# Layer 0: the FIR filters in one block with the routing, v laid out by channel on chip

## The chip, the cores and the metric

The kernel runs on one core of one Trainium2 chip. The metric is device time in microseconds (us) of one execution, median of three runs, lower is better. Five engines have queues of their own: TensorE (PE, matmuls), VectorE (DVE), ScalarE (ACT), GpSimd (POOL) and SyncE (SP, which issues DMAs here). They meet only through semaphores. Everything is float32.

## The reference, cut to what matters

Two transformer-like layers on 16 sequences of 512 tokens with 128 channels. Layer 0 is a delta-rule attention with four heads of 32 channels, two depthwise FIR filters over v, and a mixture of eight experts (two per token). The part at stake:

```python
v = silu(short_conv(xn @ v_proj_w.T, v_conv_w)).reshape(b, l, h, dv)
fir_s = fir_conv(v, fir_short_w)    # 7 taps, one filter per channel, causal
fir_l = fir_conv(v, fir_long_w)     # 31 taps
branches = jnp.stack([fir_s, fir_l, delta_out, v], axis=-2)
# experts: the two highest of 8 router logits of each token, softmax over the two
```

## The kernel before

The program is a row of phases. Each phase is a block of its own: SP clears the phase's semaphores, all engines meet, they work, they meet again. No instruction of a phase starts before the phase ahead has ended on all engines.

`phase_project` works through 8 pairs of sequences: layernorm, projections to q, k, v, short convolutions on VectorE (L296), gates, router logits. VectorE transposes the results in 32x32 blocks into `head` (L312, L316): partition = position in a chunk plus 32 times the head, free axis = part (q, k, v, gates), chunk of 32 tokens, channel. SP stores `head` to DRAM. GpSimd computes 1/sqrt of the variances (`roots`, L246 and L248) that the layernorm of the next pair waits for, and issues DMAs that zero the 10 MB of slots of the experts, three ahead of the loop and one per turn.

`phase_route`, layer 0, finds each token's two experts and their places in the slots. It is a chain of some 65 VectorE instructions, with two counts on TensorE (`psC`, `psN`: four matmuls of 512 columns) and one Exp on ScalarE in it. Its SP queue loads 2 MB of Toeplitz rows `toep` and reads v of all 16 sequences back from DRAM into `v_all` (partition, sequence, chunk, channel).

`phase_fir` runs over the 32 channels d of a head. A 31-tap filter over chunks of 32 is two 32x32 matrices (this chunk and the one before) per head and filter. For each d the four heads' blocks are copied into a block-diagonal 128x128 matrix `diag` (L479: GpSimd one head, ScalarE one, VectorE two), TensorE multiplies it with channel d of all sequences and chunks (256 columns, then 240 for the chunk before; L557 and L558, for two filters), and ScalarE and VectorE each copy one filter's 256 columns from PSUM to `fir` (L506, L528). `diag` and PSUM have two buffers. A float32 matmul shows as two MATMUL records in the profile, each with a weight load (PEld).

`phase_delta` follows and reads `fir`.

Of the kernel before, what the change touches and what calls it, by code (L numbers as in the profile page):

```python
# [12 lines left out]
P = 128  # L13
# [97 lines left out]
def quad(q):  # L111
    return slice(C * q, C * q + C)


def phase_project(nc, dram, keep):


    with ExitStack() as ctx:
# [60 lines left out]
        head_stored = sem2("head_stored")  # L179
        dve_own = signals.own("dve_own")  # L180
# [4 lines left out]
        pool_passed = signals.one("pool_passed")  # L185
# [3 lines left out]
        def _(sp):  # L189
# [28 lines left out]
            next_x(0)  # L218
            with sp.Fori(0, PAIRS - 2) as i:
                next_x(i + 1)  # L220
                for b in range(2):
                    store_head(b, i)
# [9 lines left out]
        @block.gpsimd  # L232
        def _(pool):
            def wait(signal, value):

                pool.wait_ge(signal, value)
                pool.sem_inc(pool_passed, 1)

            own = Chain(pool, pool_own)
            nc.gpsimd.memset(power[:], -0.5).then_inc(power_set, 1)  # L240
            nc.gpsimd.memset(zeros[:], 0.0).then_inc(zeroed, 1)

            def roots(i):
                for b in range(2):
                    wait(ln_stats[b], START + i + 1)
                    own.link(nc.gpsimd.tensor_scalar(var[b][:], moments[b][:, :, 1], EPS, None, ALU.add))  # L246

                    nc.gpsimd.tensor_tensor(rstd[b][:], var[b][:], power[:], ALU.pow).then_inc(rstd_ready[b], 1)  # L248
                own.restart()

            pool.wait_ge(power_set, START + 1)
            roots(0)
            pool.wait_ge(zeroed, START + 1)


            flat = dram["slots0"].rearrange("(g p r) d -> g p (r d)", p=P, r=2048 // D)
            for g in range(ZEROS - (PAIRS - 1)):
                pool.dma_start(flat[g], zeros[:]).then_inc(slots_zeroed, 16)
            with pool.Fori(1, PAIRS) as i:
                roots(i)  # L260
                pool.dma_start(flat[bass.ds(i + (ZEROS - PAIRS), 1)].rearrange("a p r -> p (a r)"), zeros[:]
                               ).then_inc(slots_zeroed, 16)
            pool.wait_ge(slots_zeroed, 16 * ZEROS)

        @block.vector
        def _(dve):
# [39 lines left out]
            def to_head(i, b):  # L306


                dve.wait_ge(head_stored[b], START + 16 * i)
                dve.wait_ge(act_ready[b], START + i + 1)  # L310
# [134 lines left out]


def phase_fir(nc, dram, keep):


    with ExitStack() as ctx:  # L450
        def sb(name, shape, dt=F32):
            return ctx.enter_context(nc.sbuf_tensor(name, shape, dt))

        signals = Signals(nc, ctx)
        sem, sem2 = signals.one, signals.two

        v_all, toep, fir = keep["v_all"], keep["toep"], keep["fir"]
        diag = [sb(f"diag{b}", [P, 2, 2, P]) for b in range(2)]

        psF = [ctx.enter_context(nc.psum_tensor(f"psF{b}", [P, 2, 2, SEQS, NCH], F32)) for b in range(2)]  # L460

        inputs_in = keep["fir_inputs_in"]
        diag_clear = sem("diag_clear")
        diag_dve = sem2("diag_dve")
        diag_pool = sem2("diag_pool")
        diag_act = sem2("diag_act")
        fir_made = sem2("fir_made")
        fir_kept = sem2("fir_kept")
        fir_act = sem2("fir_act")
        pool_passed = signals.one("pool_passed")  # L470
        block = signals.block()


        IN = 16 * (1 + SEQS)

        def blocks_of(copy, qs, b, d):

            for q in qs:
                ins = copy(diag[b][quad(q), :, :, quad(q)],  # L479
                           toep[quad(q), bass.ds(d, 1)].rearrange("p a f (k m) -> p (a f) k m", m=C))  # L480
            return ins

        @block.gpsimd
        def _(pool):
            def wait(signal, value):

                pool.wait_ge(signal, value)
                pool.sem_inc(pool_passed, 1)

            for b in range(2):  # L490
                nc.gpsimd.memset(diag[b][:], 0.0).then_inc(diag_clear, 1)
            pool.wait_ge(diag_clear, START + 2)
            pool.wait_ge(inputs_in, IN)
            with pool.Fori(0, C // 2) as i:
                for b in range(2):
                    wait(fir_made[b], START + i)
                    blocks_of(nc.gpsimd.tensor_copy, (0,), b, 2 * i + b).then_inc(diag_pool[b], 1)

        @block.scalar
        def _(act):  # L500
            act.wait_ge(diag_clear, START + 2)
            act.wait_ge(inputs_in, IN)
            def keep_long(i, b):

                act.wait_ge(fir_made[b], START + i + 1)
                nc.scalar.copy(fir[:, :, 1, :, bass.ds(2 * i + b, 1)].rearrange("p s c a -> p s (c a)"),  # L506
                               psF[b][:, 1, 0]).then_inc(fir_act[b], 1)

            def blocks(i, b):
                blocks_of(nc.scalar.copy, (1,), b, 2 * i + b).then_inc(diag_act[b], 1)  # L510

            for b in range(2):
                blocks(0, b)
            with act.Fori(0, C // 2 - 1) as i:
                for b in range(2):
                    keep_long(i, b)
                    blocks(i + 1, b)
            for b in range(2):
                keep_long(C // 2 - 1, b)

        @block.vector
        def _(dve):
            dve.wait_ge(diag_clear, START + 2)
            dve.wait_ge(inputs_in, IN)
            def keep_short(i, b):

                dve.wait_ge(fir_made[b], START + i + 1)
                nc.vector.tensor_copy(fir[:, :, 0, :, bass.ds(2 * i + b, 1)].rearrange("p s c a -> p s (c a)"),  # L528
                                      psF[b][:, 0, 0]).then_inc(fir_kept[b], 1)

            def blocks(i, b):
                blocks_of(nc.vector.tensor_copy, (2, 3), b, 2 * i + b).then_inc(diag_dve[b], 1)

            for b in range(2):
                blocks(0, b)
            with dve.Fori(0, C // 2 - 1) as i:
                for b in range(2):
                    keep_short(i, b)
                    blocks(i + 1, b)
            for b in range(2):  # L540
                keep_short(C // 2 - 1, b)

        @block.tensor
        def _(pe):
            pe.wait_ge(inputs_in, IN)
            with pe.Fori(0, C // 2) as i:
                for b in range(2):
                    d = 2 * i + b
                    for ready in (diag_pool, diag_act, diag_dve):
                        pe.wait_ge(ready[b], START + i + 1)  # L550

                    pe.wait_ge(fir_kept[b], START + i)
                    pe.wait_ge(fir_act[b], START + i)
                    for f in range(2):
                        v_d = v_all[:, :, :, bass.ds(d, 1)].rearrange("p s c a -> p s (c a)")
                        v_before = v_all[:, :, 0:NCH - 1, bass.ds(d, 1)].rearrange("p s c a -> p s (c a)")
                        nc.tensor.matmul(psF[b][:, f, 0], diag[b][:, f, 0, :], v_d, start=True, stop=False)  # L557
                        ins = nc.tensor.matmul(psF[b][:, f, 0, :, 1:NCH], diag[b][:, f, 1, :], v_before,  # L558
                                               start=False, stop=True)
                    ins.then_inc(fir_made[b], 1)  # L560
# [777 lines left out]
def phase_route(nc, dram, keep, layer):  # L1338
# [5 lines left out]
    BIG = float(1 << 20)  # L1344
    with ExitStack() as ctx:
# [29 lines left out]
        if layer == 1:  # L1375
# [12 lines left out]
            psM = ctx.enter_context(nc.psum_tensor("psM", [P, 2, SLOT_TILES], F32))  # L1388
        psC = [ctx.enter_context(nc.psum_tensor(f"psC{k}_l{layer}", [P, NT, E], F32)) for k in range(K)]
# [9 lines left out]
        if layer == 1:  # L1399
# [4 lines left out]
            table_made = sem("table_made")  # L1404
        dve_own = signals.own("dve_own")
# [3 lines left out]
        def _(sp):  # L1409
# [5 lines left out]
            if layer == 0:  # L1415

                sp.dma_start(keep["toep"][:], dram["toep"]).then_inc(keep["fir_inputs_in"], 16)
                for n in range(SEQS):
                    sp.dma_start(keep["v_all"][:, n].rearrange("p c d -> p (c d)"), dram["head"][n, :, 2, :]
                                 ).then_inc(keep["fir_inputs_in"], 16)  # L1420
# [3 lines left out]
        @block.gpsimd  # L1424
        def _(pool):
            nc.gpsimd.memset(ones[:], 1.0).then_inc(ones_set, 1)

        @block.scalar
        def _(act):
            act.wait_ge(gaps_ready, START + 1)  # L1430
# [1191 lines left out]
```

## Time and profile before

| | us |
|---|---|
| runs | 1972.3, 1973.78, 1974.29; median 1973.78 |
| profiled execution, its own time | 1968.66 |
| span of its profile, first to last instruction | 1967.0 |
| `phase_project` | 0 to 251.39 |
| `phase_route`, layer 0 | 251.39 to 284.72 |
| `phase_fir` | 284.72 to its last instruction's end at 394.94 |
| `phase_delta` | first instructions of its block at 400.52 |

Over the whole span TensorE is busy 77%, VectorE 60%, ScalarE 42%, GpSimd 38%; the mean granted TensorE clock is 0.872 of full speed. Times of a row of the timeline are from the start of the span; "x2" says that two records are merged into one row, and its duration then runs from the first start to the last end. The brackets give idle time of that engine before the row and what ended it.

### The profile page before, as it was taken

What the parts mean: (1) busy time and instruction counts of PE and PEld (TensorE: products, weight loads), DVE (VectorE), ACT (ScalarE), POOL (GpSimd) and SP (SyncE); (2) the same over time, 40 slices, a digit from 0 to 9 for tenths busy, and PEclk for the clock granted to TensorE, in tenths of its full rate; (3) what the DMA queues carried; (4) which work ended last, traced back from release to release, by engine and by line L of the source; (5) the groups of instructions that cost most, each with busy time, mean ns of one, the idle gap of its engine ahead of it and who ended that gap; (6) DMA issues with size and microseconds to landing.
All of it is one profiled execution on the core that took longest, in us unless ns stands there. A gap on an engine that the chain in (4) does not pass through costs nothing. (4 is left out here: it accounts for less than half of the span.)

```text
span 1967.0 us, 52680 instructions
## 1 busy us (share of the span) xinstructions
PE 1510.7 (77%) x21086; PEld 1193.5 (61%) x21086; DVE 1189.1 (60%) x2174; ACT 835.3 (42%) x1387; POOL 741.5 (38%) x667
## 2 busy tenths in 40 slices
PE   5676639938777878878516999996699999378775
PEld 2333314437677777777414777774588888367665
DVE  5877653334567678667673444442599998644332
ACT  4666502334454355344222343431576677042221
POOL 2011000035365574474340000001777772037776
PEclk8888859968978797887767999998799999789998
DMA  4444140034214414412233444443223321037674
GB/s 162 160 154 166 75 152 0 0 94 106 71 36 104 126 51 104 122 56 65 74 88 97 142 140 139 140 145 92 66 70 81 81 71 37 13 92 214 185 185 109
DMA packets 275810, 199.94 MB, mean 102 GB/s; under 512 B 89355, under 2 KB 243980, under 8 KB 272160
## 3 DMA queue, kind: packets, MB, share of 16 engines
q1 hardware_dynamic: 259584, 155.14, 27.4%
q0 software_dynamic: 16032, 41.98, 7.1%
q8 instruction: 151, 2.47, 0.5%
q14 instruction: 43, 0.35, 0.1%
HBM read 117.35 MB, written 68.16 MB: 94 GB/s over the span
## 5 line engine op out<-in xcount | busy, mean ns | idle before, releaser
L1233 PE MATMUL psA<-arows,pair_p 64*64 64x64 f32 (+1 forms) x5120 | 214.2, 249 | 25.0 <-ACT arows L888 12.2
L1233 PEld LDWEIGHTS psA<-arows,pair_p 64*64 64x64 f32 x5120 | 203.8, 167 | 36.8 <-issue 34.3
L2224 POOL DMA_INDIRECT got<-scratch_rows,slot x128 | 168.3, 1315 | 37.6 <-issue 37.3
L1711 ACT ACTIVATE relu_l<-psEH_l 128x512 f32<-128x512 f32 x160 | 95.5, 597 | 180.5 <-PE psEH_l L1779 180.5
L1736 DVE TENSOR_TENSOR ehid_l<-relu_l 128x512 f32<-128x512 f32 x160 | 110.7, 692 | 70.3 <-ACT relu_l L1711 68.3
L877 ACT ACTIVATE pair_p<-powT,side 128x512 f32<-128x512 f32 x160 | 106.6, 714 | 107.2 <-DVE powT L1039 89.1
L1790 PE MATMUL psY_l<-w_down_l,ehid_l 128*128 128x128 f32 x1280 | 149.3, 275 | 0.0
L1779 PE MATMUL psEH_l<-rowsT_l,w_up_l 128*128 128x512 f32 x320 | 146.9, 603 | 1.7 <-ACT rowsT_l L1700 1.7
L1790 PEld LDWEIGHTS psY_l<-w_down_l,ehid_l 128*128 128x128 f32 x1280 | 146.1, 192 | 0.5 <-issue 0.5
L818 POOL DMA_INDIRECT scratch_slots<-xnr,slot x128 | 125.1, 977 | 37.0 <-issue 36.5
L2241 POOL MEMSET neg_half<- 128x4 f32 x1 | 0.1, 106 | 332.1 <-POOLq L95 332.1
L1901 POOL DMA_INDIRECT rows_x<-scratch_slots,from x80 | 82.3, 1029 | 75.1 <-POOLq L95 51.0
L296 DVE SCALAR_TENSOR_TENSOR conv<-psQKV,taps,conv 128x511 f32<-128x511 f32 (+2 forms) x144 | 95.9, 740 | 18.2 <-ACT conv L373 18.2
L1299 PE MATMUL psS<-imq,state 32*32 32x64 f32 x1920 | 63.5, 253 | 56.0 <-DVE state L1057 45.7
L1779 PEld LDWEIGHTS psEH_l<-rowsT_l,w_up_l 128*128 128x128 f32 x320 | 58.8, 194 | 61.3 <-issue 59.0
L807 POOL TENSOR_TENSOR cen<-branch,nmean 128x2048 f32<-128x2048 f32 x16 | 58.3, 3646 | 99.9 <-DVE mixT L1126 88.8
L1722 DVE COPY outs_l<-psY_l 128x512 f32<-128x512 f32 x40 | 27.6, 691 | 109.2 <-PE psY_l L1790 109.2
L1910 POOL DMA_INDIRECT out_dram<-outs_x,to x80 | 80.7, 1008 | 24.4 <-issue 22.9
L2024 PE MATMUL psY_x<-w_down_x,hid_x 128*128 128x128 f32 x640 | 82.5, 285 | 0.0
L557 PE MATMUL psF<-v_all,diag 128*128 x128 | 66.9, 611 | 20.2 <-POOL diag L479 20.2
L1299 PEld LDWEIGHTS psS<-imq,state 32*32 32x32 f32 x1920 | 41.8, 123 | 65.4 <-issue 60.1
L2011 PE MATMUL psH_x<-rowsT_x,w_up_x 128*128 128x256 f32 x320 | 80.0, 395 | 1.5 <-ACT rowsT_x L1932 0.9
(263 smaller groups left out, 3502.3 us busy)
## 6 DMA issues: line engine op xcount, KB each, us to landing
scratch_head<-head SPq DMA_DIRECT2D x16, 1024.0 KB, 3.9
head_t<-scratch_head SPq DMA_DIRECT2D x16, 768.0 KB, 5.0
scratch_slots<-zeros POOLq DMA_DIRECT2D x10, 1024.0 KB, 5.7
rows_l<-scratch_slots SPq DMA_DIRECT2D x40, 256.0 KB, 3.0
w_up_l<-in_w_fc SPq DMA_DIRECT2D x40, 256.0 KB, 2.7
w_down_l<-in_w_down SPq DMA_DIRECT2D x40, 256.0 KB, 2.9
scratch_rows<-outs_l SPq DMA_DIRECT2D x40, 256.0 KB, 2.8
w_up_x<-in_w_fc SPq DMA_DIRECT2D x40, 256.0 KB
```

The lines of the kernel that those rows point to most:

```text
L296: last[j] = own.step(nc.vector.scalar_tensor_tensor(out=conv[b][:, j, lag:LEN], in0=psQKV[:, j, 0:LEN - lag], scalar=taps[:, j, TAPS - 1 - ...
L818: pool.indirect_dma_start(out=dram["slots0"][:, :], out_offset=bass.IndirectOffsetOnAxis(ap=keep["slot"][:, tile, k:k + 1], axis=0), in_=x ...
L877: ins = A.activation(out[:, :, k], block, ACT.Copy, scale=side[:, k:k + 1])
L1233: ins = mm(psA[b][half(s), u, part], left[half(s), u].rearrange("p k d -> p (k d)"), right[half(s), u, part], start=True, stop=True)
L1299: ins = mm(psS[quad(q), b, u], state[quad(q), b, u % 2], imq[b][quad(q), u], start=False, stop=True, skip_group_check=True)
L1711: nc.scalar.activation(relu[b][:, m], psH[:, m], ACT.Relu).then_inc(relu_ready[b], 1)
L1736: nc.vector.tensor_tensor(hid[b][:, m], relu[b][:, m], relu[b][:, m], ALU.mult).then_inc(hid_dve[b], 1)
L1779: mm(psH[:, m], w_up[b][:, bass.ts(m, P)], rowsT[b][:], start=True, stop=True).then_inc(up_made[b], 1)
L1790: ins = mm(psY[b][:, t], hid[b][:, m, bass.ts(t, P)], w_down[b][:, m], start=(m == 0), stop=(m == FT - 1))
L1901: pool.indirect_dma_start(out=rows[b][:, t].rearrange("p k d -> p (k d)"), out_offset=None, in_=both_rows(dram)[:, :], in_offset=bass.Indi ...
L2024: ins = mm(psY[b][:, bass.ts(t, P)], hid[b][:, m, bass.ts(t, P)], w_down[b][:, m], start=(m == 0), stop=(m == FT - 1))
L2224: pool.indirect_dma_start(out=got[k][n % 2][:, t, :], out_offset=None, in_=dram["rows0"][:, :], in_offset=bass.IndirectOffsetOnAxis(ap=at, ...
```

## The change

- `phase_fir` is gone; its work is done inside `phase_route` of layer 0, unrolled over d. GpSimd makes all four heads' blocks of `diag`, ScalarE copies both filters (512 columns) in one instruction, VectorE has no part in the filters.
- `v_all` becomes (partition, channel, sequence, chunk), so that a matmul reads 256 contiguous columns. GpSimd writes it during the projections, one copy per sequence, from `head`; VectorE's next transposes into that `head` buffer wait for the copy.
- `toep` is loaded in the projections, by SP, behind the second pair's loads of x. The 16 loads of v from DRAM are gone.
- GpSimd's queue in the projections is unrolled: two pairs of `roots` first, then the zeroing DMAs, the two copies and the `roots` two pairs on.
- In the block, TensorE does the first count after channel 4 and the second after channel 8; ScalarE does the Exp after its copy of channel 9.

```diff
@@ phase_project
+        v_copied = sem2("v_copied")
...
             next_x(0)
+            sp.dma_start(keep["toep"][:], dram["toep"]).then_inc(keep["toep_in"], 16)
...
+            def by_channel(i):
+                for b in range(2):
+                    pool.wait_ge(head_ready[b], START + i + 1)
+                    nc.gpsimd.tensor_copy(keep["v_all"][:, :, 2 * i + b],
+                                          head[b][:, 2].rearrange("p (c d) -> p d c", d=C)).then_inc(v_copied[b], 1)
             pool.wait_ge(power_set, START + 1)
             roots(0)
+            roots(1)
             pool.wait_ge(zeroed, START + 1)
-            for g in range(ZEROS - (PAIRS - 1)):
-                pool.dma_start(flat[g], zeros[:]).then_inc(slots_zeroed, 16)
-            with pool.Fori(1, PAIRS) as i:
-                roots(i)
-                pool.dma_start(flat[bass.ds(i + (ZEROS - PAIRS), 1)]...
+            for i in range(PAIRS):
+                for g in range(ZEROS * i // PAIRS, ZEROS * (i + 1) // PAIRS):
+                    pool.dma_start(flat[g], zeros[:]).then_inc(slots_zeroed, 16)
+                by_channel(i)
+                if i + 2 < PAIRS:
+                    roots(i + 2)
...
                 dve.wait_ge(head_stored[b], START + 16 * i)
+                dve.wait_ge(v_copied[b], START + i)
@@ phase_route, layer 0
-                for n in range(SEQS):
-                    sp.dma_start(keep["v_all"][:, n]..., dram["head"][n, :, 2, :])...
...
+    COUNT_AFTER = (4, 8)
+    EXP_AFTER = 9
+            psF = [ctx.enter_context(nc.psum_tensor(f"psF{b}", [P, 2, 512], F32)) for b in range(2)]
...
+                for d in range(C):                                    # GpSimd
+                    if d >= 2:
+                        pool.wait_ge(fir_made, START + d - 1)
+                    for q in range(QD):
+                        ins = nc.gpsimd.tensor_copy(diag[d % 2][quad(q), :, :, quad(q)],
+                                                    toep[quad(q), d].rearrange("p f (k m) -> p f k m", m=C))
+                    ins.then_inc(diag_ready, 1)
...
+            def keep_filtered(d):                                     # ScalarE
+                act.wait_ge(fir_made, START + d + 1)
+                nc.scalar.copy(fir[:, :, :, :, d].rearrange("p s f c -> p f s c"),
+                               psF[d % 2][:, :, 0:SEQS * NCH].rearrange("p f (s c) -> p f s c", c=NCH)
+                               ).then_inc(fir_kept, 1)
...
+            def filter_channel(d):                                    # TensorE
+                b = d % 2
+                pe.wait_ge(diag_ready, START + d + 1)
+                if d >= 2:
+                    pe.wait_ge(fir_kept, START + d - 1)
+                for f in range(2):
+                    out = psF[b][:, f, 0:SEQS * NCH]
+                    nc.tensor.matmul(out, diag[b][:, f, 0, :], v_all[:, d].rearrange("p s c -> p (s c)"),
+                                     start=True, stop=False)
+                    ins = nc.tensor.matmul(out.rearrange("p (s c) -> p s c", c=NCH)[:, :, 1:NCH], diag[b][:, f, 1, :],
+                                           v_all[:, d, :, 0:NCH - 1], start=False, stop=True)
+                ins.then_inc(fir_made, 1)
@@ phase_attention0
-            keep["v_all"] = inner.enter_context(nc.sbuf_tensor("v_all", [P, SEQS, NCH, C], F32))
+            keep["v_all"] = inner.enter_context(nc.sbuf_tensor("v_all", [P, C, SEQS, NCH], F32))
...
+            phase_project(nc, dram, keep)
             phase_route(nc, dram, keep, 0)
-            phase_fir(nc, dram, keep)
```

## Rows read from the trace of the kernel before

**Rows 1.** Windows: start:end, length; busy PE, PEld, DVE, ACT, POOL; clock; DMA share, GB/s.

```profile
251.39:284.72 33.33, 7.53 (x8) 2.35 (x8) 25.84 (x65) 1.54 (x2) 0.20 (x2) 0.55 0.55 192
284.72:394.93 110.21, 107.47 (x256) 53.64 (x256) 37.10 (x96) 32.29 (x64) 10.01 (x34) 0.97 0.00 0
```

**Rows 2.** Timeline of one FIR channel: start, duration, engine, line.

```profile
299.55 0.99 PE L558 MATMUL psF<-v_all,diag 128*128 x2
...
300.66 0.64 ACT L506 COPY fir<-psF 128x256 f32 x1 [2.29 <-PE psF L558]
300.79 0.28 POOL L479 COPY diag<-toep 32x128 f32 x1 [3.08 <-PE psF L558]
```

**Rows 3.** Timeline, TensorE in the expert phases (256 and 512 contiguous columns).

```profile
1101.46 3.60 PE L1779 MATMUL psEH_l<-rowsT_l,w_up_l 128*128 128x512 f32 x8
...
1856.44 1.89 PE L2011 MATMUL psH_x<-rowsT_x,w_up_x 128*128 128x256 f32 x8
```

**Rows 4.** Single lines: durations in ns, least/median/most, first and last start.

```profile
L1932 ACT COPY rowsT_x<-psT_x x40: 372/372/373, 1754.0 to 1945.2; 128x256 f32<-128x256 f32 x40
...
L1700 ACT COPY rowsT_l<-psXT_l x40: 580/584/587, 1055.8 to 1343.9; 128x512 f32<-128x512 f32 x40
...
L506 ACT COPY fir<-psF x32: 638/734/749, 290.6 to 394.3; 128x256 f32 x30, 128x256 f32<-128x256 f32 x2
...
L479 POOL COPY diag<-toep x32: 279/283/289, 286.1 to 387.8; 32x128 f32 x32
```

**Rows 5.** Timeline, start of the routing and start of the FIR.

```profile
251.40 1.28 ACT L1432 ACT_TABLE_LOAD   x1 [7.67 <-PEq L95]
...
254.42 0.17 DVE L1484 TENSOR_SCALAR desc_l<-expert_l 128x8 f32<-128x8 f32 x1 [8.09 <-DMA group<-in_group]
...
255.35 0.69 DVE L1476 TENSOR_TENSOR flag_l<-logits,best_l 128x512 f32<-128x512 f32 x1
...
284.72 0.98 POOL L491 MEMSET diag<- 128x512 f32 x2 [33.12 <-POOLq L95]
...
286.13 0.52 POOL L479 COPY diag<-toep 32x128 f32 x2 [0.43 <-POOL diag L491]
...
286.76 1.22 PE L557 MATMUL psF<-v_all,diag 128*128 x2 [20.20 <-POOL diag L479]
```

**Rows 6.** Windows, first microseconds of the FIR, columns as in the first group.

```profile
284.72:290.00 5.28, 3.24 (x8) 2.48 (x9) 0.94 (x4) 0.50 (x2) 1.50 (x4) 0.50 0.00 0
```

**Rows 7.** Timeline, the FIR's last copy and the next block's first instruction.

```profile
394.27 0.66 ACT L506 COPY fir<-psF 128x256 f32<-128x256 f32 x1 [2.62 <-PE psF L558]
...
400.53 0.10 POOL L829 MEMSET side<- 128x2 f32 x1 [12.45 <-POOLq L95]
```

**Rows 8.** Timeline of the delta phase, VectorE beside GpSimd.

```profile
600.53 1.18 DVE L1107 TENSOR_TENSOR cen<-cen 128x1024 f32<-128x1024 f32 x1
600.65 2.18 POOL L780 TENSOR_TENSOR arows<-arows,masks 128x512 f32<-128x512 f32 x1 [4.63 <-DVE powT L1032]
...
601.74 1.64 DVE L1108 TENSOR_TENSOR cen<-cen 128x512 f32<-128x512 f32 x1
```

**Rows 9.** Timeline, start of the projections.

```profile
21.36 1.84 ACT L373 ACTIVATE conv<-psQKV,taps 128x512 f32<-128x512 f32 x3
21.80 0.87 DVE L272 BATCH_NORM_STATS2 stats<-xt 128x6 f32<-128x128 f32 x4 [9.64 <-DMA xt<-in_x]
...
24.86 6.00 DVE L296 SCALAR_TENSOR_TENSOR conv<-psQKV,taps,conv 128x511 f32<-128x511 f32 x9
```

**Rows 10.** Timeline, one turn of the projections.

```profile
102.35 1.04 POOL L248 TENSOR_TENSOR rstd<-var,power 128x4 f32<-128x4 f32 x1
...
106.49 0.67 DVE L316 STREAM_TRANSPOSE head<-chan 128x512 f32<-128x512 f32 x1
...
115.27 2.14 DVE L284 TENSOR_SCALAR xn<-xt,moments,rstd 128x128 f32<-128x128 f32 x8 [0.23 <-issue]
```

**Rows 11.** Timeline, the last transpose of the projections.

```profile
245.66 0.67 DVE L316 STREAM_TRANSPOSE head<-chan 128x512 f32<-128x512 f32 x1
```

More of the change, by code:

```diff
@@ L184, in phase_project @@
         ZEROS = G0 * GS * D // (P * 2048)
-        pool_passed = signals.one("pool_passed")
         block = signals.block()
@@ L233, in _ @@
         def _(pool):
-            def wait(signal, value):
-                pool.wait_ge(signal, value)
-                pool.sem_inc(pool_passed, 1)
             own = Chain(pool, pool_own)
@@ L244, in roots @@
                 for b in range(2):
-                    wait(ln_stats[b], START + i + 1)
+                    pool.wait_ge(ln_stats[b], START + i + 1)
                     own.link(nc.gpsimd.tensor_scalar(var[b][:], moments[b][:, :, 1], EPS, None, ALU.add))
@@ L249, in roots @@
                 own.restart()
+            def by_channel(i):
[3 more added lines that the diff above has]
+                                          head[b][:, 2].rearrange("p (c d) -> p d c", d=C)).then_inc(v_copied[b], 1)
+            flat = dram["slots0"].rearrange("(g p r) d -> g p (r d)", p=P, r=2048 // D)
             pool.wait_ge(power_set, START + 1)
             roots(0)
+            roots(1)
             pool.wait_ge(zeroed, START + 1)
-            flat = dram["slots0"].rearrange("(g p r) d -> g p (r d)", p=P, r=2048 // D)
-            for g in range(ZEROS - (PAIRS - 1)):
-                pool.dma_start(flat[g], zeros[:]).then_inc(slots_zeroed, 16)
-            with pool.Fori(1, PAIRS) as i:
-                roots(i)
-                pool.dma_start(flat[bass.ds(i + (ZEROS - PAIRS), 1)].rearrange("a p r -> p (a r)"), zeros[:]
-                               ).then_inc(slots_zeroed, 16)
+            for i in range(PAIRS):
[4 more added lines that the diff above has]
+                    roots(i + 2)
             pool.wait_ge(slots_zeroed, 16 * ZEROS)
@@ L444, in _ @@
             turn(PAIRS - 1, False)
[L447 to L560, printed above, removed]
@@ L1388, in phase_route @@
             psM = ctx.enter_context(nc.psum_tensor("psM", [P, 2, SLOT_TILES], F32))
+        if layer == 0:
+            v_all, toep, fir = keep["v_all"], keep["toep"], keep["fir"]
+            diag = [sb(f"diag{b}", [P, 2, 2, P]) for b in range(2)]
+            psF = [ctx.enter_context(nc.psum_tensor(f"psF{b}", [P, 2, 512], F32)) for b in range(2)]
         psC = [ctx.enter_context(nc.psum_tensor(f"psC{k}_l{layer}", [P, NT, E], F32)) for k in range(K)]
@@ L1404, in phase_route @@
             table_made = sem("table_made")
+        if layer == 0:
+            diag_clear = sem("diag_clear")
+            diag_ready = sem("diag_ready")
+            fir_made = sem("fir_made")
+            fir_kept = sem("fir_kept")
         dve_own = signals.own("dve_own")
@@ L1414, in _ @@
                 sp.dma_start(dst[:], dram[name]).then_inc(const_in, 16)
-            if layer == 0:
-                sp.dma_start(keep["toep"][:], dram["toep"]).then_inc(keep["fir_inputs_in"], 16)
-                for n in range(SEQS):
-                    sp.dma_start(keep["v_all"][:, n].rearrange("p c d -> p (c d)"), dram["head"][n, :, 2, :]
-                                 ).then_inc(keep["fir_inputs_in"], 16)
         CONSTS = 16 * (4 if layer == 0 else 3)
@@ L1426, in _ @@
             nc.gpsimd.memset(ones[:], 1.0).then_inc(ones_set, 1)
+            if layer == 0:
+                for b in range(2):
+                    nc.gpsimd.memset(diag[b][:], 0.0).then_inc(diag_clear, 1)
+                pool.wait_ge(diag_clear, START + 2)
+                pool.wait_ge(keep["toep_in"], 16)
+                for d in range(C):
[5 more added lines that the diff above has]
+                    ins.then_inc(diag_ready, 1)
         @block.scalar
         def _(act):
-            act.wait_ge(gaps_ready, START + 1)
-            if layer == 0:
-                nc.scalar.activation(over[:], row[:], ACT.Exp).then_inc(exp_ready, 1)
+            def keep_filtered(d):
[3 more added lines that the diff above has]
+                               ).then_inc(fir_kept, 1)
+            if layer == 0:
+                for d in range(C):
+                    keep_filtered(d)
+                    if d == EXP_AFTER:
+                        act.wait_ge(gaps_ready, START + 1)
+                        nc.scalar.activation(over[:], row[:], ACT.Exp).then_inc(exp_ready, 1)
             else:
+                act.wait_ge(gaps_ready, START + 1)
                 nc.scalar.activation(pexp[:], rest[:], ACT.Exp).then_inc(exp_ready, 1)
@@ L1443, in _, with count @@
             pe.wait_ge(const_in, START + CONSTS)
-            for k in range(K):
+            def count(k):
                 pe.wait_ge(chosen, START + k + 1)
@@ L1450, in _ @@
                                  ).then_inc(counted, 1)
+            def filter_channel(d):
[10 more added lines that the diff above has]
+                ins.then_inc(fir_made, 1)
+            if layer == 0:
+                for d in range(C):
+                    filter_channel(d)
+                    for k in range(K):
+                        if d == COUNT_AFTER[k]:
+                            count(k)
+            else:
+                count(0)
             if layer == 1:
@@ L2520, in _ @@
             output(N - 1)
-PHASES = [phase_project, phase_attention0, phase_experts0, phase_linear, phase_tokens1]
+PHASES = [phase_attention0, phase_experts0, phase_linear, phase_tokens1]
 def build(nc, dram):
@@ L2532, in build @@
             "group": ctx.enter_context(nc.sbuf_tensor("group", [P, G0], I32)),
-            "fir_inputs_in": ctx.enter_context(nc.semaphore("fir_inputs_in")),
+            "toep_in": ctx.enter_context(nc.semaphore("toep_in")),
             "slots_zeroed": ctx.enter_context(nc.semaphore("slots_zeroed")),
```

## The prediction

> **What bounds the kernel now.** I read the windows of the stretch first, then the timeline of one channel, then the single lines. The windows show two blocks one behind the other that need different engines [rows 1]: in the routing VectorE is busy 25.84 of 33.33 us and TensorE 7.53; in the FIR TensorE is busy 107.47 of 110.21 us, all others a third or less. So the FIR is TensorE's, and the routing fits beside it. The FIR's 256 records fill 107.47 us, 0.42 us each, 3.36 us per channel.
>
> Now look at why a record takes 0.42 us. L557 streams 256 columns, L558 240. In the expert phases eight records of 256 columns take 1.89 us [rows 3]; one record's own duration there is about 0.38, so they start (1.89 - 0.38) / 7 = 0.216 us apart. Eight records of 512 columns take 3.60 us, some 0.43 apart. The FIR's 256 columns cost what 512 cost elsewhere. The granted clock is 0.97 over the stretch [rows 1], so it isn't the clock. What differs is that `v_all` is read with a step of 32 elements, 128 bytes. And in the first microseconds, at a granted clock of 0.50 (1.2 GHz) until 290 [rows 6], the records are no slower: 8 records in the 3.24 us that it was busy, 0.41 each. The stream waits for memory and not for the array. The Trainium skill, SBUF — State Buffer, section "Door 1: The DMA port swizzle", says that SBUF has lines of 16 bytes and that each access that goes to a new line pays a penalty; by that rule four float32 apart is where striding stops being free, and the trace's 0.42 against 0.216 us agrees with it.
>
> **The part that goes.** From 251.39 (routing starts) to 400.53 (first instruction of the delta phase [rows 7]) are 149.1 us. All of it is replaced by one block. Its length, step by step:
>
> 1. *Start to first matmul, 3.1 us.* TensorE waits for the constants; VectorE got them at 254.42, 3.0 us in [rows 5]. GpSimd's clears (0.98) and four copies (two took 0.52, so 1.0) [rows 5] are through before that, and `toep` and `v_all` are there since the projections.
> 2. *Half clock, 1.75 us.* TensorE has idled for over 10 us, as before the old FIR, where the granted clock was 0.50 until 290, 3.5 us after the first matmul [rows 5, 6]. The old reads didn't feel it; contiguous ones do, and run at half pace for these 3.5 us.
> 3. *32 channels at 1.70 us, 54.4 us.* TensorE alone: half of 3.36 = 1.68, and eight starts 0.216 apart give 1.73 with none of them shortened to 240 columns; call it 1.67 to 1.73. Two loops with two buffers run beside it. GpSimd starts its copies 0.25 us after the last matmul's end (299.55 + 0.99 = 300.54, copy at 300.79 [rows 2]); four copies of 0.283 [rows 4] that overlap a little take 1.0; then 0.1 to TensorE and 0.2 for the weights: 1.56 us. ScalarE starts 0.12 after, and its 512 columns take: contiguous 256 and 512 cost 0.372 and 0.584, so 0.16 fixed; the strided 256 cost 0.638 to 0.734, so 1.9 to 2.2 ns a column, and 512 of them 1.1 to 1.3 [rows 4]; with 0.3 behind it, 1.5 to 1.7 us. TensorE needs either back 1.68 - 0.17 = 1.5 us after the end of the channel two before. So all three engines are nearly balanced: a channel from first start to end is 7 x 0.21 + 0.38 = 1.85, a loop of two channels (1.56 + 1.85) = 3.41, or 1.70 a channel. Bounds: 1.67 (TensorE alone) and, with ScalarE at twice 0.734 = 1.47 and copies that don't overlap, (1.9 + 1.85) / 2 = 1.9.
> 4. *Counts, 3.4 us.* Eight records of 512 columns at 0.43 [rows 3], now in TensorE's stream.
> 5. *Exp, 0.8 us.* A table load of 1.28 [rows 5] and a small activation of some 0.3 sit behind the copy of channel 9 and in front of that of channel 10; ScalarE has about 0.4 to spare per channel, and the two buffers take part of the rest. Bounds 0 and 1.6.
> 6. *VectorE against GpSimd, 2 us.* The row to see: GpSimd's L780 starts at 600.65 while VectorE's L1107, two inputs in SBUF, runs until 601.71, and takes 2.18 us; VectorE's L1108 then waits in turn and takes 1.64 us for 512 elements [rows 8], where the routing's L1476 of that size takes 0.69 [rows 5]. They exclude each other. The routing has 11 instructions of 512 elements with two SBUF inputs, 7.6 us, and GpSimd is now in the loop that feeds TensorE. Half the copies' chance of landing in one, less the slack of the cold start: 2 us, bounds 0 and 7.6.
> 7. *Tail, 1.5 us.* The last channel's copy of 1.2 and the way there.
> 8. *Closing, 5.6 us.* 394.93 to 400.53 [rows 7], unchanged: the delta phase's semaphores are the same.
>
> Sum 3.1 + 1.75 + 54.4 + 3.4 + 0.8 + 2 + 1.5 + 5.6 = 72.6 us. Saved: 149.1 - 72.6 = 76.5. VectorE's chain, at most 284.72 - 254.42 = 30.3 us long [rows 5], stalls for the counts and the Exp (the latter at 3.1 + 1.75 + 17 + 3.4 + 2.8 = 28 us), and even if all of it came after that it would end at 58, ahead of the block's last copy at 67. That cover is 9 us thick.
>
> **The projections.** *Loads of x.* VectorE idles 9.64 us for the second pair's x until 21.80, and its convolution starts at 24.86, though ScalarE had its input ready at 23.20 [rows 9]. Three 1 MB zeroing DMAs went out just ahead of these loads; now they come after, and `toep` (2 MB) is behind the loads on the same queue. So x lands earlier and the convolution starts at 23.2: 1.6 us, of which I take 1.3 (TensorE's half clock there eats a little). *The copy by channel.* Per turn GpSimd must copy v of the second sequence after 107.16 and then do two pairs of roots, 2.7 us with the 1.04 us of L248, before the layernorm at 115.27 [rows 10]. So a copy may take 5.4 us before anyone waits. Its price isn't in the trace: below, four times the 0.283 of a 128-element copy = 1.1 [rows 4]; above, 2.18 for 512 elements of two inputs, even with a wait in it [rows 8]. I take 1.3: hidden, cost nothing. The Trainium skill, GPSIMD Engine Reference, section "7. Performance pitfalls for Q7 kernels", speaks against this copy: reads that step over 8 bytes cost 2.9 cycles an element instead of 1.9. By it the copy takes an estimated 1.24 us, and the sum stays. The last copy lies after 246.33, in the 5 us to the next block in which head's store lands [rows 11, 5]. The new wait of VectorE stands in front of the next transposes into the same buffer, over 10 us later. Four semaphores more: 0.2 us.
>
> Total 76.5 + 1.3 - 0.2 = 77.6 us. The profiled execution took 1968.66, 0.26% under the median of 1973.78; a saving in a fixed stretch carries over in microseconds: 1973.8 - 77.6 = **1896 us**.
>
> **Rivals.**
> - *Paced by ScalarE or GpSimd (0.17).* If 512 strided columns from two PSUM banks in a four-level pattern cost 2.0 us or more, or GpSimd's copies collide with VectorE for as long as that is active, a channel costs about 2.2: 32 x 0.5 = 16 us more, 1912. For it: three engines within 0.2 us of each other, and the exclusion of [rows 8]. The Trainium skill, GPSIMD Engine Reference, section "8. Key points", says the same of the shared interfaces; the trace agrees, 1.64 against 0.69. Against: VectorE is active in half of the block only.
> - *The reads don't get faster (0.06).* If it isn't the stride (or the clock stays at 0.50), a channel stays at 3.36: 32 x 1.66 = 53 us more, minus what items 2 and 6 then no longer cost, about 1946. Against: [rows 3].
> - *Slower: GpSimd holds the projections (0.03).* The copies into `v_all` sit in front of the roots that the next layernorm needs. Above 5.4 us each they push the turn by two copies' excess. It loses the 78 us over seven turns, 11 a turn, from about 11 us a copy on; at 12 us the time is about 1982. Against: that is 22 ns an element, ten times the rows.
> - *Same (0.01)*: a mixture of these.
> - *Forecast (0.73).* Own range 1889 to 1906.
>
> Faster by over 0.2% (about what a measurement of this kernel can tell from no change) 0.96, within 0.01, slower 0.03. The range takes in the bounds below (items 5 and 6 at nothing, TensorE alone: 1891, less a little) and reaches into the first rival: 1888 to 1914.
>
> **What the profile after would show.** One block of some 67 us between the projections' end, near 250, and the delta phase's first instruction near 323. Records of L557's successor 0.21 to 0.22 us apart, granted clock 0.50 for the first 3 to 4 us and 1.00 then. ScalarE's copy of 512 columns at 1.1 to 1.3 us; GpSimd's four copies within 1.1 us, except where a two-input instruction of VectorE overlaps. A gap of about a microsecond in TensorE near channel 12. In the projections GpSimd's copy under 2.2 us and the turn's length unchanged; first convolution near 23.2. I'm wrong if TensorE waits in every channel for ScalarE or GpSimd (items 3, 6), if the records stay 0.42 apart, or if the delta phase, whose work doesn't change, takes another time.

## The result and the profile after

The changed kernel takes 1883.06 us (median of 4 runs, 1877.36 to 1888.83) against 1973.54 (4 runs, 1972.3 to 1974.29): ratio 0.9542, 95% interval 0.9508 to 0.9577, 90.5 us less. I forecast 1896, 77.6 us less, with a range of 1888 to 1914. The direction was right, the time is 5 us below the range. The profiled execution took 1877.36 us, its span is 1875.4.

Where the time went, by the starts of the phases in the two traces:

| stretch | before | after | difference |
|---|---|---|---|
| projections | 251.39 | 251.62 | +0.2 |
| routing and FIR, to the delta phase's first instruction | 149.14 | 71.61 | -77.5 |
| delta phase, whose code is untouched | 651.19 | 636.76 | -14.4 |
| experts of layer 0 | 312.40 | 312.44 | 0.0 |
| rest | 602.9 | 603.0 | +0.1 |

The block that I worked out at 72.6 us is 71.6. The miss is in a phase for which I had no term at all. Another time of the delta phase was one of the signs by which I would be wrong, and it came true.

First the block. The timeline after, its start, one channel, one collision and its end:

```profile
251.63 0.20 POOL L1318 MEMSET ones_l<- 128x128 f32 x1 [4.20 <-POOLq L95]
...
254.95 1.19 PE L1375 MATMUL psF<-v_all,diag_l 128*128 128x256 f32 x2 [14.77 <-DMA group<-in_group]
...
273.80 1.04 ACT L1338 COPY fir<-psF 128x512 f32<-128x512 f32 x1 [0.64 <-PE psF L1377]
...
273.83 1.27 POOL L1329 COPY diag_l<-toep 32x128 f32<-32x128 f32 x4 [0.40 <-PE psF L1377]
...
287.62 0.69 DVE L1471 TENSOR_TENSOR place_l<-place_l,psC_l 128x512 f32<-128x512 f32 x1
...
287.85 3.37 POOL L1329 COPY diag_l<-toep 32x128 f32<-32x128 f32 x8 [0.40 <-PE psF L1377]
...
288.34 0.69 DVE L1472 TENSOR_TENSOR place_l<-place_l,sel_l 128x512 f32<-128x512 f32 x1
...
289.57 0.70 PE L1375 MATMUL psF<-v_all,diag_l 128*128 128x256 f32 x2
...
290.02 0.71 DVE L1475 TENSOR_TENSOR flag_l<-sel_l,ends_l 128x512 f32<-128x512 f32 x1
...
317.14 1.01 ACT L1338 COPY fir<-psF 128x512 f32<-128x512 f32 x1 [0.64 <-PE psF L1377]
...
323.23 0.10 POOL L716 MEMSET side<- 128x2 f32 x1 [8.14 <-POOLq L95]
```

In the middle rows ScalarE's copy (1.04) and GpSimd's four (1.27) run side by side and are both done before TensorE, 1.68 us a channel, wants them. Then watch GpSimd at 287.85: eight copies take 3.37 us instead of 2.6. VectorE's L1472 and L1475, each with two inputs in SBUF, run among them, and of the eight the copy that overlaps L1472 takes 0.678 us and the one that overlaps L1475 takes 0.655, the others 0.29. TensorE's next channel starts at 289.57, 1.95 us after the one before it instead of 1.67. The single lines (least/median/most in ns) show the same: ScalarE hardly varies, GpSimd's copies go up to 756.

```profile
L1329 POOL COPY diag_l<-toep x128: 279/287/756, 252.8 to 314.8; 32x128 f32<-32x128 f32 x128
...
L1338 ACT COPY fir<-psF x32: 1011/1046/1068, 258.6 to 317.1; 128x512 f32<-128x512 f32 x32
```

The windows of the same trace (length; busy PE, PEld, DVE, ACT, POOL; granted clock) answer to [rows 1] and [rows 6]: the FIR and both counts in 62.25 us, of which the first 5.05 at a granted clock of 0.50. The next 0.4 us, at 0.72, hold the step: the half clock ends near 260.2, 5.3 us after the first matmul.

```profile
254.95:317.20 62.25, 60.91 (x264) 50.33 (x264) 26.68 (x65) 33.76 (x34) 37.85 (x122) 0.96 0.00 1
254.95:260.00 5.05, 5.05 (x12) 4.17 (x13) 4.69 (x8) 1.06 (x1) 1.69 (x5) 0.50 0.00 0
...
260.00:260.40 0.40, 0.40 (x3) 0.34 (x2) 0.36 (x2) 0.00 (x0) 0.35 (x2) 0.72 0.00 0
```

Then the delta phase, in windows with the same columns. Before:

```profile
400.53:1051.72 651.19, 450.16 (x13440) 417.45 (x13440) 423.50 (x650) 281.07 (x431) 331.12 (x246) 0.79 0.31 84
```

After:

```profile
323.23:959.99 636.76, 433.47 (x13440) 402.13 (x13440) 423.13 (x650) 280.56 (x431) 331.63 (x246) 0.82 0.32 85
```

The same 13440 TensorE records; VectorE, ScalarE and GpSimd are busy for the same time to half a microsecond. Only TensorE's busy time (450 to 433) and the granted clock (0.79 to 0.82) differ. So the question for the chip was: did the change give the delta phase a better clock, or was that the execution's luck?

### The profile page after: what moved, and what is told of

Same layout as the page of the kernel before. It is cut to its first block and busy times, and to the rows that moved or that the text cites. A ratio compares the mean times of both kernels' runs of the same rounds, so it can differ in the third digit from the quotient of the medians.

```text
span 1875.4 us, 52076 instructions
## 1 busy us (share of the span) xinstructions
PE 1438.7 (77%) x21086; PEld 1171.2 (62%) x21086; DVE 1152.8 (61%) x2078; ACT 835.7 (45%) x1355; POOL 790.5 (42%) x779
## 5 line engine op out<-in xcount | busy, mean ns | idle before, releaser
L1120 PE MATMUL psA<-arows,pair_p 64*64 64x64 f32 (+1 forms) x5120 | 203.4, 243 | 28.3 <-ACT arows L775 13.8
L1120 PEld LDWEIGHTS psA<-arows,pair_p 64*64 64x64 f32 x5120 | 193.7, 160 | 39.1 <-issue 36.5
L1717 PEld LDWEIGHTS psEH_l<-rowsT_l,w_up_l 128*128 128x128 f32 x320 | 58.8, 194 | 61.4 <-issue 59.1
L251 POOL COPY v_all<-head 128x512 f32<-128x512 f32 x16 | 16.9, 1054 | 188.4 <-DVE head L319 188.4
L1870 ACT COPY rowsT_x<-psT_x 128x256 f32<-128x256 f32 x40 | 14.9, 372 | 152.7 <-PE psT_x L1938 150.9
```

What stands on the lines that cost most here:

```text
L1120: ins = mm(psA[b][half(s), u, part], left[half(s), u].rearrange("p k d -> p (k d)"), right[half(s), u, part], start=True, stop=True)
L1717: mm(psH[:, m], w_up[b][:, bass.ts(m, P)], rowsT[b][:], start=True, stop=True).then_inc(up_made[b], 1)
```

## The experiments

**The changed kernel again.** No edit.

> The changed kernel unchanged, to see how much its delta phase varies. In the first profile the block of routing and FIR took 71.6 us (251.63 to 323.23, my sum was 72.6), but the delta phase, whose code is the same, took 636.8 us instead of 651.2. Theory A (the clock is luck): the granted clock steps between 0.50 and 1.00 in the delta phase, and how these steps fall on its work differs from execution to execution; the delta phase takes 634 to 655 us here and the whole time scatters over 10 us. Theory B (what came before): the FIR's long dense stretch of TensorE ahead of the delta phase cost it clock; the delta phase takes 637 us again, within 2.

Measured: 1886.98 us (5 runs, 1884.48 to 1891.53) beside 1968.65 for the kernel before on the same chip (9 runs, 1962.9 to 1970.81): ratio 0.9601, 0.9584 to 0.9619. The block is 71.35 us, the delta phase 645.13, 8 us more than in the first trace of the same kernel:

```profile
322.45:967.58 645.13, 442.91 (x13440) 411.16 (x13440) 424.20 (x650) 280.57 (x431) 331.39 (x246) 0.80 0.31 84
```

**Dense matmuls ahead of the delta phase.**

```diff
                     for k in range(K):
                         if d == COUNT_AFTER[k]:
                             count(k)
+                pe.wait_ge(fir_kept, START + C)
+                for n in range(125):
+                    nc.tensor.matmul(psF[0][:, 0, :], ones[:], v_all[:, 0:2].rearrange("p d s c -> p (d s c)"),
+                                     start=True, stop=True)
```

> The changed kernel with 125 matmuls of 512 contiguous columns (250 records, 107 us) put on TensorE behind the FIR, so that the delta phase again comes after a long dense stretch. The extra matmuls write a PSUM buffer that nobody reads. Both theories: the block grows by 107 us to 179. Theory A: the delta phase is 634 to 655 us, no different from the changed kernel's, and the time is about 1883 + 107 = 1990, within 8. Theory B: it goes back to 651 us or above, and the time is about 2004.

**Idling ahead of the delta phase.**

```diff
+            idle = sb("idle", [P, 2048])
...
+            pool_own = signals.own("pool_own")
...
                     ins.then_inc(diag_ready, 1)
+                own = Chain(pool, pool_own)
+                pool.wait_ge(fir_kept, START + C)
+                for n in range(60):
+                    own.link(nc.gpsimd.memset(idle[:], 0.0))
+                own.restart()
```

> The changed kernel with some 110 us of idling behind the FIR (60 chained memsets on GpSimd of a tile nobody reads, TensorE waits). Same shift of the delta phase as with the dense matmuls, the opposite history. Both: the block grows by some 110 to 120 us. Theory A: delta phase 634 to 655. Theory B: 637 us or less, at least 12 us less than behind the dense stretch.

Measured for the two: blocks of 178.52 and 182.85 us, delta phases of 652.16 and 645.01 in the profiles. These two profiles differ by 7 us in theory B's direction, though the delta phase behind the idling isn't at its 637. The medians don't bear out its price: taking the block's length from each leaves 1995.81 - 178.5 = 1817.3 us behind the dense stretch and 1997.51 - 182.85 = 1814.7 behind the idle one, 2.6 us apart where theory B wanted 12, and each kernel scatters over 7 to 8 us by itself (four runs each, 1991.7 to 2000.07 and 1994.55 to 2001.66). Theory B's price is excluded; a smaller effect, of some microseconds, is not.

**Strided reads in the new block.** The copy by channel made contiguous, the matmuls strided:

```diff
-                    nc.gpsimd.tensor_copy(keep["v_all"][:, :, 2 * i + b],
-                                          head[b][:, 2].rearrange("p (c d) -> p d c", d=C))
+                    nc.gpsimd.tensor_copy(keep["v_all"][:, 2 * i + b].rearrange("p c d -> p (c d)"), head[b][:, 2])
...
-                    nc.tensor.matmul(out, diag[b][:, f, 0, :], v_all[:, d]...
+                    nc.tensor.matmul(out, diag[b][:, f, 0, :], v_all[:, :, :, d]...
...
```

> The changed kernel with v_all in its old layout (partition, sequence, chunk, channel): GpSimd copies contiguously, the matmuls read with a step of 128 bytes again. Everything else as changed. My theory: the records start 0.42 us apart, a channel takes 3.36 us, the block 71.6 + 32 x 1.68 - 2 (half clock no longer felt, no collisions on the path) = 123 us, and the time is about 1883 + 51 = 1934. Rival (the layout is worth nothing, GpSimd and ScalarE pace it): the block stays at 72 us.

Measured: 1936.22 us (4 runs), block 120.28, 3 us less than expected: I had taken off 2 us for the half clock and the collisions, and with the Exp nearly 5 go (by the items further below). TensorE's timeline of this kernel is that of [rows 2] again, a pair of records every 0.84 us:

```profile
300.40 1.04 PE L1375 MATMUL psF<-v_all,diag_l 128*128 128x256 f32 x2
301.27 0.98 PE L1377 MATMUL psF<-v_all,diag_l 128*128 128x240 f32 x2
302.08 1.04 PE L1375 MATMUL psF<-v_all,diag_l 128*128 128x256 f32 x2
```

So inside the new block the layout is worth 120.3 - 71.6 = 48.7 us, and all the rest of the change, with strided reads, 149.1 - 120.3 = 28.8: one block, v left on chip, the loops unrolled and the copies divided otherwise between the engines. GpSimd's copy of 512 elements takes 0.610 us here and 1.055 in the changed kernel, the price of its step of 128 bytes.

**The kernel before and the changed one, once more.** No edits.

> The kernel before, unchanged, for a second trace of its delta phase and more runs beside the changed kernel's on one chip. Theory A (the delta phase's length is how the clock's steps fall, no property of the change): its delta phase is 643 to 656 us, not the 651.2 of the first trace to the microsecond, routing and FIR 149.1 within 0.5. Theory B (the FIR ahead of it costs it clock), which the runs with dense matmuls and with idling already spoke against: 651 or above every time.

> The changed kernel, unchanged, a third trace. Block 71.3 to 71.7 us. Theory A: delta phase anywhere from 636 to 653 us. Saving in the medians 77 to 90 us; if the true saving is the block's 77.5 and a few, the ratio is near 0.960.

Measured: the kernel before, 1971.48 us (12 runs, 1965.13 to 1977.88), block 149.27, delta phase 651.26 in its profile. So the second half of the expectation for it (another delta phase than in the first trace) isn't seen: both traces of the kernel before have 651.2 to 651.3, which is what theory B said. What speaks for theory A is the runs: these twelve spread over 13 us, where the first four lay within 2. Without the block, all 51 runs of the kernel before lie between 1811 and 1831 us, and the 15 of the changed one between 1806 and 1824, so the two overlap over most of their width. The changed kernel: 1887.62 (6 runs, 1881.16 to 1895.2) beside 1972.48 (17 runs), ratio 0.9593, 0.9563 to 0.9622; block 71.61, delta phase 641.04.

**TensorE earlier, Exp elsewhere.**

```diff
-                    keep_filtered(d)
-                    if d == EXP_AFTER:
+                    if d == 5:
                         act.wait_ge(gaps_ready, START + 1)
                         nc.scalar.activation(over[:], row[:], ACT.Exp).then_inc(exp_ready, 1)
+                    keep_filtered(d)
...
-            pe.wait_ge(ones_set, START + 1)
-            pe.wait_ge(const_in, START + CONSTS)
+            if layer == 1:
...
             def count(k):
+                if layer == 0:
+                    pe.wait_ge(ones_set, START + 1)
+                    pe.wait_ge(const_in, START + CONSTS)
```

> The changed kernel with two edits in the block: TensorE waits for the routing's constants only ahead of its first count, and ScalarE does the Exp ahead of its copy of channel 5, where TensorE is busy with the first count, instead of behind channel 9. Theory: TensorE starts 1.0 us earlier (its first blocks are ready at 2.3 us, the constants at 3.3), and the stall behind the Exp (0.4 to 0.7 us) goes: block 71.6 - 1.5 = 70.1 us. Rival: the start is spent at half clock anyway and VectorE's two-input instructions now collide with GpSimd elsewhere: block 71 to 71.6. The time itself can't tell 1.5 us from none.

Measured: block 70.03 us, 1.6 less, as forecast. Half of it is the start (first matmul 2.5 us into the block instead of 3.3), half the FIR (61.4 us for 62.15). Time 1887.47 us (4 runs), no different, as forecast too.

**VectorE's chain behind the FIR.**

```diff
-    COUNT_AFTER = (4, 8)
-    EXP_AFTER = 9
+    COUNT_AFTER = (C - 1, C - 1)
+    EXP_AFTER = C - 1
...
+            if layer == 0:
+                dve.wait_ge(diag_ready, START + C)
```

> The changed kernel with VectorE's routing chain, both counts and the Exp put behind the FIR: VectorE starts when GpSimd has made its last block. No collision of VectorE and GpSimd is left during the FIR. If the collisions cost what I took (2 us) the FIR from its first to its last record takes 62.1 - 3.4 (counts) - 2 - 0.5 (Exp) = 56.2 us; if they cost nothing, 58.2. The block grows to 98 to 100 us because the chain of 28.8 us is now behind it.

Measured (a single run, of 1903.14 us; only its stretches are used): the FIR's records run from 253.22 to 309.37, 56.15 us, and no copy of GpSimd is stretched any more:

```profile
L1329 POOL COPY diag_l<-toep x128: 281/288/295, 251.2 to 307.1; 32x128 f32<-32x128 f32 x128
```

The changed kernel's 62.15 less 3.44 for the counts is 58.7, so collisions and Exp cost 2.6 us together. With the Exp moved (the kernel above: 252.67 to 314.04, less 3.44, 57.9) the difference reads 1.8 for the collisions and 0.75 for the Exp. This split is rough: the half clock lasted 5.3, 5.7 and 4.8 us in the three kernels, worth up to 0.5 us between them, and moving the Exp also moves VectorE's chain against the copies. The block is 91.54 us where I had expected 98 to 100. VectorE starts at 307.51, 3 us before the FIR's last copy ends, which I hadn't allowed for; the rest of that miss is my sum.

**Semaphores raised by five engines.** On top of the kernel with the early start:

```diff
+        if len(rest) > 20:
+            with self.nc.Block() as block:
+                @block.sync
+                def _(sp):
+                    self.clear(sp)
+            with self.nc.Block() as block:
+                def share(k):
+                    def run(eng):
+                        for s in rest[k::5]:
+                            eng.sem_inc(s, START)
+                    return run
+                for k, engine in enumerate((block.sync, block.scalar, block.gpsimd, block.vector, block.tensor)):
+                    engine(share(k))
+            return self.ctx.enter_context(self.nc.Block())
```

> The kernel with the early TensorE start and the moved Exp, plus another way to set the semaphores ahead of a phase: where a phase has more than 20, SP only clears them and after one more meeting each of the five engines raises a fifth of them (before, SP raised all; from the last copy to the delta phase's first instruction 5.1 us pass in the changed kernel). Theory: the gap is SP's raising one semaphore after the other, and shrinks to 1.5 to 2.5 us; block 70.0 - 3 = 67 us; 1 to 2 us less each ahead of the projections and the linear phase; time about 1882. Rival: the gap is fetching the next phase's instructions or SP's clearing, and the added meeting makes it longer by 0.5 us.

Measured: from ScalarE's last copy to the delta phase's first instruction 3.4 us instead of 5.1, block 68.10 us; the projections start 0.9 us earlier and the linear phase 2.2 us (experts' phase 310.20 for 312.4). The semaphore instructions themselves tell where the gap goes, first in the changed kernel, then here (durations in ns as before):

```profile
L101 SPq EVENT_SEMAPHORE  x75: 17/17/17, 318.6 to 322.9; - x75
...
L104 SPq EVENT_SEMAPHORE  x16: 17/17/17, 315.6 to 316.4; - x16
...
L104 PEldq EVENT_SEMAPHORE  x15: 51/51/51, 315.7 to 317.8; - x15
```

In the changed kernel SP raises 75 semaphores, one every 0.058 us, which fills 4.3 of the 5.1 us: the theory had the gap right. The fifths are not equal, though. SP is through with its 16 after 0.9 us, TensorE's queue needs 2.2 us for its 15, one every 0.16 us, and all wait for it.

The time is 1889.88 us (5 runs, 1884.14 to 1894.3) beside 1967.23. The three stretches give 3.5 + 0.9 + 2.2 = 6.6 us, of which the stretch behind the experts takes 1 to 2 back (604.9 us, 602.5 to 603.8 in the other eleven traces). The runs don't show the rest: against the kernel before this one saves 77.4 us, the changed kernel 81.7 and 84.9. Whether that is the scatter or this kernel has a longer delta phase isn't shown. The one in its profile is the longest of all, at the lowest clock:

```profile
318.25:977.39 659.14, 452.67 (x13440) 421.23 (x13440) 425.54 (x650) 281.03 (x431) 330.67 (x246) 0.78 0.31 83
```

**The layout alone.** Routing and FIR as two blocks as before, the projections and v's layout as changed:

```diff
...
-                        v_d = v_all[:, :, :, bass.ds(d, 1)].rearrange("p s c a -> p s (c a)")
+                        v_d = v_all[:, bass.ds(d, 1)].rearrange("p a s c -> p (a s) c")
...
```

> The kernel before with only v's new layout, GpSimd's copies and the projections of the changed kernel; routing and FIR stay two blocks, the work on diag and the PSUM copies stays spread over three engines. Theory: the FIR's records start 0.21 us apart, its block goes from 115.8 us (284.72 to 400.53) to about 64.5 (2.0 to the first record, 53.6 + 2.5 for half clock, 0.8, 5.6), the routing stays 33.3: 98 us together, a saving of 51 of the 77.5; one block is worth the other 26. Rival (two engines more in the loop pace it): 1.9 us a channel, 104 us. Time of the rest as in all others, so about 1916.

Measured: 1919.19 us (4 runs) beside 1967.23, the two blocks 102.46 us. That is nearer the rival (104) than the theory (98): records are 0.21 apart within a channel, but before every second channel TensorE pauses, two channels in 3.69 us instead of 3.36. One of the pauses:

```profile
301.32 0.46 DVE L482 COPY diag<-toep 32x128 f32 x2
...
302.27 0.30 PEld L560 LDWEIGHTS psF<-v_all,diag 128*128 128x128 f32 x2 [0.49 <-issue]
```

VectorE's two blocks, the last that TensorE needs, are ready at 301.78; the 0.49 us to the weight load are put down to issuing and not to another engine. The loops here are rolled, and TensorE does register work once a channel; in the changed kernel they are unrolled. How much is VectorE and how much the loop wasn't separated. From first to last record the FIR takes 60.65 us, 4.5 more than with VectorE's chain behind it.

Layout alone gives 46.7 us. The rest of the change, on top of it, gives 30.9: the two phases as one, the other division of the copies and the unrolled loops.

## Why the prediction was wrong

**The block (items 1 to 8): right in sum, 72.6 forecast, 71.6 measured.** By item, forecast then measured: first matmul 3.1, 3.3. Half clock 1.75, 2.6 (it lasted 5.3 us from the first matmul, not 3.5). Channels at full clock 54.4, 53.7 (56.15 less half of the 4.8 us at half clock there; 1.68 each, TensorE alone). Counts 3.4, 3.4. Exp and collisions together 2.8, 2.3 to 2.6. Tail 1.5, 1.05. Closing 5.6, 5.1. No item is off by more than 0.9 us, and the misses partly cancel, which is luck. ScalarE's copy was 1.05, just under my 1.1 to 1.3; GpSimd's four copies took 1.27, not 1.0, and still fit by a hair. The stride was the cause of the FIR's 0.42 us a record, as the layout's undoing and its doing alone both show.

**The projections: wrong by 1.3 us.** x did land early and the first convolution started at 23.46, not 24.86. But both traces end the projections' last transpose at 246.33: the lead comes and goes along the way, and was last lost where TensorE's clock stood at 0.50 from 209.0 to 212.4, a stretch that the trace before has at 1.00. In twelve traces the routing starts between 249.6 and 251.8, in the kernel before's two at 251.4 and 249.6.

**The rest: the step that failed.** "A saving in a fixed stretch carries over in microseconds" treats the other 1820 us as a constant and 1973.78 as its sum to 0.3%. It is not one. Twelve traces of the delta phase, the same instructions each:

| granted clock in the delta phase | its length, us |
|---|---|
| 0.82 | 636.8, 641.0 (changed) |
| 0.81 | 643.4 (VectorE last) |
| 0.80 | 645.1 (changed), 645.0 (idle first), 648.4 (early TensorE), 651.3 (before), 652.2 (dense first) |
| 0.79 | 651.2 (before), 650.8 (strided), 650.5 (layout alone) |
| 0.78 | 659.1 (shared start) |

The changed kernel alone covers 636.8 to 645.1. VectorE, ScalarE and GpSimd are equally busy in all of them; TensorE's busy time goes with the clock. The delta phase's TensorE work has gaps, its granted clock steps between 0.50 and 1.00 many times, and where the steps fall differs from execution to execution. The time lost to the half clock, length times (1 - clock), goes from 117 to 144 us over the twelve traces, and the length follows it with a correlation of 0.95, some 0.7 us for each us lost. That is shown as a correlation; I didn't hold the clock fixed in an experiment. So of the 90.5 us, 77.5 are the block. Of the 13 others, 6 to 9 didn't come back in the repeats, and what I take them for is two small samples: the first four runs of before lay above the middle of the 47 that followed (1960.48 to 1980.23, medians 1968.65, 1972.48, 1971.48 and 1967.23), and the first four of the changed kernel hold the two shortest of its 15 (1877.36 to 1895.2). The repeats say 81.7 and 84.9 us saved.

**What stays open.** Taking block from time leaves, in the repeats, 1819 to 1823 us for the kernel before (1968.65, 1971.48 and 1972.48 less 149.2) and 1816 for the changed one. Of these 4 to 7 us I can name none; a small effect of what goes before on the delta phase's clock (2.6 us between dense and idle) would have the right sign and isn't told from chance.

**The rivals.** "Paced by ScalarE or GpSimd": no, though GpSimd is within 0.1 us of it (its four copies of 272.15 end at 273.42 us, TensorE's next weight load starts at 273.48), and with the work spread as before (layout alone) TensorE does pause before every second channel. The Trainium skill's rule on the shared interfaces (GPSIMD Engine Reference, section "8. Key points") names contention with VectorE instructions that have two SBUF inputs. The traces agree: all 7 stretched copies of the 128 overlap one of these, none is stretched when these are put behind, and the price is 1.3 to 1.8 us. "The reads don't get faster": no. "GpSimd holds the projections": its copy takes 1.055 us, a fifth of the slack. (The price of that rival at 12 us a copy doesn't follow from its own terms: seven turns of two copies, each 6.6 us too long, cost 92 us, and 1896 + 92 is 1988 and not 1982.) The Trainium skill's rule for reads with a large step (same page, section "7. Performance pitfalls for Q7 kernels"), by which I had estimated 1.24, has the right sign: 1.055 against 0.610 contiguous, 1.7 times where the rule has 1.5.

The range was too narrow for one reason: its ends were built from the block's items alone (and its lower sum is nearer 1892 than the 1891 stated). The scatter of the unchanged rest, 8 us and more either way, was the largest uncertainty and wasn't in it. The three runs of before, 2 us apart, hid it; but the 0.26% between the profiled execution and the median, which I saw and passed by, was 5 us of it.

## What to carry to other kernels

Look at what a matmul's moving operand steps over: 128 bytes between columns doubled the time of each of 256 records, and undoing it was worth 47 to 49 us, where all the rest of the change was worth 29 to 31. A block whose engines' loops were all costed from rows came out within 1 us of the forecast 72.6, with some luck between its items. But a phase whose TensorE work comes with gaps has a granted clock that steps, and its length is then a distribution (here 637 to 659 us); put its width into the range, and read the worth of a small edit from its own stretch, not from the total.

## What the runs showed that I had not expected

- A column read at a step of 128 bytes costs TensorE the same at a granted clock of 0.50 as at 1.00 (0.41 to 0.42 us a record), and as much as a contiguous one at 0.50.
- Copies with a step of 128 bytes on one side: ScalarE 1.046 us for 512 columns written so, 0.584 contiguous [rows 4]; GpSimd 1.055 read so, 0.610 contiguous. In the FIR before, 256 such columns took ScalarE 0.734 [rows 4], with the layout alone 0.66; in both VectorE wrote with the same step at the same time, in the first TensorE read with it too. TensorE's reads alone don't stretch such a copy: the 512 columns take 1.047 us with strided matmuls beside them and 1.046 with contiguous ones. What made the 0.734 isn't shown.
- Raising a semaphore costs SP 0.058 us and TensorE's queue 0.16 us. 75 of them, raised by SP alone, are 4.3 of the 5.1 us between two phases; spread equally over five engines they cost 2.2 us, the time of TensorE's fifth.
